# Wide attention heads: scores from fp32 queries and keys on 64 array rows each, in place of stacked bf16 parts

## The diff under test

The fp32 queries and keys are kept in a new tile `QK` (three pairs deep, two sides), written by the rope itself. The scores of a head come from one fp32 matmul on its own 64 partitions, so the two heads of a pair use rows 0 to 63 and 64 to 127 of the array, each into its own bank. `row` goes from four bf16 matmuls to two fp32, `col` from six bf16 (and two for the maxima) to two fp32 (and the same two). The split steps, their casts and residuals, the stacking DMAs and the spill and reload of the normed rows go away.

```diff
-        A, B = ([sb(f"{x}{u}", [128, k, 2, L], BF16) for u in range(2)] for x, k in (("A", 3), ("B", 2)))
+        self.QK = sb("QK", [128, 3, 2, L])
...
-        self.OUTT, self.TA = [sb("OUTT", [128, L])], sb("TA", [128, 2, L])
+        self.OUTT, self.TA = [sb("OUTT", [128, L])], sb("TA", [128, L])[:, :]
...
-        self.split_steps(m // 8 + 2, 3 * d + 2)
+        if d == 2 and m // 8 + 2 < 8:
+            self.qk(m // 8 + 2, 1)
...
+    def head(self, j, side, h):
+        return self.QK[64 * h:64 * h + 64, j % 3, side, :]
...
             elif kind == "row":
-                t, q, u = step[3], step[4], j % 3
-                pe.wait_ge(self.stack_in, self.stacked(2 * (j + 1)))
+                t, q = step[3], step[4]
+                pe.wait_ge(self.rope_done, 2 * (j + 1))
                 r.empty(pe, step)
                 for h in range(2):
-                    for K in (self.KA, self.KB):
-                        ins = pe.matmul(ps[:, 512 * h:512 * h + 512], self.QA[u][:, h, t * 128:(t + 1) * 128],
-                                        K[u][:, h, 512 * q:512 * q + 512], start=K is self.KA, stop=K is self.KB)
+                    ins = pe.matmul(ps[:, 512 * h:512 * h + 512], self.head(j, 0, h)[:, t * 128:(t + 1) * 128],
+                                    self.head(j, 1, h)[:, 512 * q:512 * q + 512], start=True, stop=True)
                 ins.then_inc(*r.fill(step))
...
-                pe.wait_ge(self.late_in, 128 * (j + 1))
                 r.empty(pe, step)
                 for h in range(2):
-                    for K, Q in ((self.KA, self.QA), (self.KB, self.QA), (self.KC, self.QB)):
-                        pe.matmul(ps[:, 512 * h:512 * h + 512], K[u][:, h, t * 128:(t + 1) * 128], Q[u][:, h, qs],
-                                  start=K is self.KA, stop=False)
+                    pe.matmul(ps[:, 512 * h:512 * h + 512], self.head(j, 1, h)[:, t * 128:(t + 1) * 128],
+                              self.head(j, 0, h)[:, qs], start=True, stop=False)
...
-            elif kind == "sp_hi":
-                k = n(*step)
-                s.wait_ge(self.rope_done, k)
...
-                s.activation(self.split(k)[0], self.TA[:, 0, :], ACT.Copy).then_inc(self.cast_done, 1)
...
-            elif kind == "sp_r1":
-                v.wait_ge(self.rope_done, n(*step))
-                v.wait_ge(self.cast_done, 3 * n(*step) - 2)
-                v.tensor_tensor(self.YV, self.TA[:, 0, :], self.split(n(*step))[0], ALU.subtract).then_inc(self.res_done, 1)
```

More of the change, by code:

```diff
@@ L866, in __init__ @@
         self.gv_d = dram("s_gv", (128, 8, 128), F32)
-        self.xn_d = dram("s_xn", (128, L), F32)
         self.gt_d = dram("s_gt", (3, 128, L), BF16)
@@ L873, in __init__ @@
         self.WT0 = self.WO[1][:, 0:2, :]
[L874 to L879, removed]
         tile = lambda u: flat(c.Y[:, u * NT:(u + 1) * NT, :])
@@ L882, in __init__ @@
         self.CSN = tile(2), tile(3)
-        parts = A[0][:, :, :, :].rearrange("p a h n -> p (a h) n")[:, 0:3, :]
+        parts = self.QK[:, 0, :, :].rearrange("p a n -> p (a n)").bitcast(BF16)[:, 0:3 * L].rearrange("p (a n) -> p a n", a=3)
         self.DF, self.DR, self.DP = (self.RT, self.PA[0][:, :]), (self.Y0, self.PA[1][:, :]), (self.GT, parts)
[L885 to L888, removed]
         self.f = flat(self.XN[:, :, :])
@@ L903, in __init__ @@
                      "gt_mid", "gt_res", "gt_lo", "gates_out", "gv_out", "raw_done", "swap_in", "turn_done",
-                     "rope_done", "cast_done", "res_done", "stack_in", "late_in", "wt_in", "spill_out", "wf_in", "xn_in", "wq_in", "wv_in", "gvj_in", "v_done", "mm_done", "m_s", "m_v", "m_in", "values_done",
+                     "rope_done", "wt_in", "wf_in", "wq_in", "wv_in", "gvj_in", "v_done", "mm_done", "m_s", "m_v", "m_in", "values_done",
                      "add_done", "o_done", "recip_done", "ot_done", "gs_in", "wo_in", "onto_done", "outt_done", "aff_done",
@@ L917, in order @@
         self.qk_first(0)
-        first, second = ([(kind, 0, 0, side) for kind in self.SPLIT] for side in range(2))
-        out.extend(first[0:2])
         self.qk_first(1)
-        out.extend(first[2:] + second)
         out.append(("gate", 0, 0))
@@ L925, in order @@
                 [("top_d", 0, 0, 0), ("gv_store", 0), ("gates_of", 0, 0), ("gates_first", 0)]]
-        split = [(kind, 0, 1, side) for side in range(2) for kind in self.SPLIT]
         for i in range(16):
@@ L930, in order @@
                 out.extend(tops.pop(0))
-            if i % 2 == 1 and 3 <= i < 13:
-                out.append(split.pop(0))
             if i == 13:
@@ L975, in turn @@
             next(rows, None)
-        self.split_steps(m // 8 + 2, 3 * d)
         if due(self.BCAST):
@@ L985, in turn @@
                     out.append(("keep", *self.pair(k), i // 8))
-        self.split_steps(m // 8 + 2, 3 * d + 1)
         h, x = part(self.SUMS)
@@ L1010, in norm_pieces @@
             self.out.append((k, b))
-            if k == "norm_out":
-                self.out.append(("spill", b))
             yield
@@ L1039, in qk @@
                 self.out.append(("weights_q", *self.pair(k + 1)))
-    SPLIT = ("sp_hi", "sp_r1", "sp_mid", "sp_r2", "sp_lo")
     def qk_first(self, side):
@@ L1046, in qk_first @@
             self.out.append(("weights_q", 0, 1))
[L1048 to L1060, removed]
     def v(self, k):
@@ L1139, in sync @@
             kind, b = step[0], step[1]
[L1140 to L1143, removed]
+            if kind == "f_load":
                 sp.wait_ge(self.rope_done, 16)
@@ L1146, in sync @@
                 sp.dma_start(self.WF2, W["s_w2"]).then_inc(self.wf_in, 16)
[L1147 to L1151, removed]
             elif kind == "gate_store":
@@ L1186, in sync @@
                 for q, o in ((0, 16), (16, -16), (64, 16), (80, -16)):
-                    sp.dma_start(self.TA[q:q + 16, 1, :], self.YV[q + o:q + o + 16, :]).then_inc(self.swap_in, 16)
+                    sp.dma_start(self.TA[q:q + 16, :], self.YV[q + o:q + o + 16, :]).then_inc(self.swap_in, 16)
             elif kind == "max_t":
@@ L1356, in tensor @@
             elif kind == "col":
-                q, t, u, qs = step[3], step[4], j % 3, slice(512 * step[3], 512 * step[3] + 512)
+                t, qs = step[4], slice(512 * step[3], 512 * step[3] + 512)
                 pe.wait_ge(self.m_in, 96 * (self.turns(b, j) + 1))
-                pe.wait_ge(self.late_in, 128 * (j + 1))
                 r.empty(pe, step)
                 for h in range(2):
-                    for K, Q in ((self.KA, self.QA), (self.KB, self.QA), (self.KC, self.QB)):
-                        pe.matmul(ps[:, 512 * h:512 * h + 512], K[u][:, h, t * 128:(t + 1) * 128], Q[u][:, h, qs],
-                                  start=K is self.KA, stop=False)
+                    pe.matmul(ps[:, 512 * h:512 * h + 512], self.head(j, 1, h)[:, t * 128:(t + 1) * 128],
+                              self.head(j, 0, h)[:, qs], start=True, stop=False)
                 for h in range(2):
@@ L1504, in scalar @@
                 r.filled(s, step)
-                if k > 1:
-                    s.wait_ge(self.cast_done, 3 * (k - 1))
+                if k > 3:
+                    s.wait_ge(self.swap_in, 64 * (k - 3))
                 s.activation(self.YV, ps, ACT.Copy, scale=1.0 if step[3] else 0.125).then_inc(self.raw_done, 1)
-            elif kind == "sp_hi":
-                k = n(*step)
-                s.wait_ge(self.rope_done, k)
-                if k > 2:
-                    s.wait_ge(self.stack_in, self.stacked(k - 1))
-                    s.wait_ge(self.late_in, 64 * (k - 1))
-                s.activation(self.split(k)[0], self.TA[:, 0, :], ACT.Copy).then_inc(self.cast_done, 1)
[L1515 to L1520, removed]
             elif kind == "max_t":
@@ L1678, in vector @@
                     r.filled(v, step)
[L1679 to L1682, removed]
+                if j > 2:
+                    r.filled(v, ("col", 0, j - 3, 1, 7))
+                v.scalar_tensor_tensor(self.QK[:, j % 3, step[3], :], ps, 1.0 if step[3] else 0.125, self.CS[:, 0, :],
                                        ALU.mult, ALU.mult).then_inc(*r.take(step))
             elif kind == "qk2":
+                dst = self.QK[:, j % 3, step[3], :]
                 r.filled(v, step)
-                v.scalar_tensor_tensor(self.TA[:, 1, :], ps, 1.0 if step[3] else 0.125, self.CS[:, 1, :],
+                if step[3]:
+                    v.wait_ge(self.rope_done, 1)
+                v.scalar_tensor_tensor(self.TA, ps, 1.0 if step[3] else 0.125, self.CS[:, 1, :],
                                        ALU.mult, ALU.mult).then_inc(*r.take(step))
@@ L1689, in vector @@
                 r.taken(v, step)
-                v.tensor_tensor(self.TA[:, 0, :], self.TA[:, 0, :], self.TA[:, 1, :], ALU.add).then_inc(self.rope_done, 1)
-            elif kind == "sp_r1":
-                v.wait_ge(self.rope_done, n(*step))
```

(18 more changed lines are left out.)

## What the kernel has to compute

```python
q = _rope(jnp.einsum('bsd,hdp->bhsp', x, Wq))
k = _rope(jnp.einsum('bsd,hdp->bhsp', x, Wk))
gv = _gate(x, Wsel_v)                                  # top 2 of 8 experts, by head
v = jnp.einsum('bsd,bhse,hedp->bhsp', x, gv, Wv)
att = jax.nn.softmax(jnp.einsum('bhsp,bhtp->bhst', q, k) / np.sqrt(P), axis=-1)   # P = 64
o = jnp.einsum('bhst,bhtp->bhsp', att, v)
go = _gate(x, Wsel_o)
return jnp.einsum('bhsp,bhse,hepd->bsd', o, go, Wo)
```

## Baseline

| what | value |
|---|---|
| measured | 1699.16 us |
| profiled execution, slowest core | 1696.2 us (8 cores: 1674.8 to 1696.2) |
| busy: PE / DVE / ACT / POOL | 1413.6 / 1111.5 / 678.8 / 588.1 us |
| wide-head stage, 560 to 1130 us: PE busy, granted clock | 568.25 us, 1.00 |
| 300 to 400 us: PE busy, granted clock | 52.45 us, 0.79 |
| 420 to 470 us: PE busy, granted clock | 39.41 us, 0.86 |

### One profiled run, no edit

How to read it: one execution, slowest core, us unless ns; L and a number is a source line. 1 busy time by engine, 2 the same in 40 slices (tenths; PEclk the granted TensorE clock), 3 DMA queues, 4 the chain that set the end, 5 groups by cost and what they waited for, 6 DMA issues and landing times.

```text
span 1696.2 us, 18099 instructions; the slowest of 8 cores (1674.8 to 1696.2 us)
## 1 busy us (share of the span) xinstructions
PE 1413.6 (83%) x5658; PEld 558.6 (33%) x5658; DVE 1111.5 (66%) x1477; ACT 678.8 (40%) x1063; POOL 588.1 (35%) x347
## 2 busy tenths in 40 slices
PE   4778787545788999999999999999438997499779
PEld 1223233221323333333333333333313442222256
DVE  1788889748787777677676766867448761396012
ACT  5576665231323323223232322241414666237623
POOL 1566667611274544554443643463030000000000
PEclk9899999976899999999999999999769999679879
DMA  3566766441212312213031221010063000500000
GB/s 107 104 132 136 136 143 146 128 103 47 46 47 53 92 38 47 63 33 76 21 77 32 49 62 58 1 36 19 1 161 123 2 2 3 112 1 1 1 1 7
DMA packets 60892, 103.73 MB, mean 61 GB/s; under 512 B 12800, under 2 KB 19592, under 8 KB 60264
## 3 DMA queue, kind: packets, MB, share of 16 engines
q1 hardware_dynamic: 60800, 102.57, 25.4%
HBM read 68.99 MB, written 8.65 MB: 46 GB/s over the span
## 4 chain that ended last, share of the span: by engine, by line
PE 60%; DVE 14%; issue 8%; ACT 4%; DMA 2%; POOL 2%; SPq 2%; DVEq 0%; POOLq 0%; ACTq 0%
PE ps L1363 9%; PE ps L1381 6%; PE ps L1408 6%; PE ps L1349 6%; PE ps L1340 5%; PE ps L2373 5%; PE ps L2345 4%; PE ps L2326 4%; DVE ps L689 2%; PE ps L1367 2%; PE ps L2686 2%; DVE n_MX L2507 2%; PE ps L2695 2%; PE ps L1333 2%; DVE s_MX L1721 1%
## 5 line engine op out<-in xcount | busy, mean ns | idle before, releaser
L1954 POOL TENSOR_TENSOR s_PA<-s_PA,shared 128x1024 f32<-128x1024 f32 x96 | 233.9, 2436 | 110.9 <-ACT shared L1540 104.0
L1540 ACT ACTIVATE shared<-ps 128x1024 f32<-128x1024 f32 x128 | 131.1, 1025 | 272.7 <-PE ps L1367 269.3
L2507 DVE TENSOR_REDUCE n_MX<-ps 128x1 f32<-128x512 f32 (+1 forms) x320 | 172.9, 601 | 68.3 <-PE ps L2326 49.3
L1721 DVE TENSOR_REDUCE s_MX<-ps 128x2 f32<-128x1024 f32 x128 | 150.6, 1217 | 52.5 <-PE ps L1349 52.4
L747 POOL TENSOR_TENSOR m_PR<-m_HH,m_CS 128x512 f32<-128x512 f32 x128 | 160.8, 1268 | 64.0 <-issue 27.8
L2442 ACT ACTIVATE n_P<-ps 128x512 f32<-128x512 f32 (+2 forms) x320 | 148.3, 536 | 66.5 <-PE ps L2348 43.8
L518 PE MATMUL ps<-m_PR,ident 128*128 128x512 f32 x256 | 140.2, 635 | 18.0 <-POOL m_PR L747 17.5
L1349 PE MATMUL ps<-s_A 128*128 128x512 bf16 x384 | 103.1, 418 | 40.0 <-DMA s_A<-XTB 22.9
L1713 DVE TENSOR_TENSOR XTB<-ps,s_GVJ 128x1024 f32<-128x1024 f32 x64 | 78.2, 1222 | 82.5 <-PE ps L1340 80.8
L1408 PE MATMUL ps<-s_OG,s_WO 128*128 128x512 f32 x256 | 126.5, 616 | 0.7 <-DVE s_OUTT L1765 0.5
L1381 PE MATMUL ps<-shared,s_V 128*64 128x512 f32 x512 | 124.1, 605 | 0.0
(11 more groups left out here) (370 smaller groups left out, 2267.7 us busy)
## 6 DMA issues: line engine op xcount, KB each, us to landing
m_CS<-m_rows_c SPq DMA_DIRECT2D x128, 256.0 KB, 4.8
s_A<-XTB SPq DMA_DIRECT2D x72, 128.0 KB, 2.3
m_BS<-m_rows_c SPq DMA_DIRECT2D x20, 256.0 KB, 7.2
s_WV<-in_s_v SPq DMA_DIRECT2D x8, 512.0 KB, 4.1
s_WO<-in_s_o SPq DMA_DIRECT2D x8, 512.0 KB, 4.1
g_w<-in_g_w SPq DMA_DIRECT2D x2, 2048.0 KB
s_TA<-XTB SPq DMA_DIRECT2D x56, 64.0 KB, 2.3
Y<-XTB SPq DMA_DIRECT2D x28, 128.0 KB, 2.3
```

Source lines behind the costliest of these rows:

```text
L1721: v.tensor_reduce(self.MX[:, q, :, t], ps.rearrange("p (h n) -> p h n", h=2), AX.X, ALU.max, negate=True).then_inc(*r.take(step))
L1954: g.tensor_tensor(PA, PA, P, ALU.add).then_inc(self.add_done, 1)
L2507: v.tensor_reduce(self.MX[:, q, hh, hp, t:t + 1], r.ap((*step, hh))[:, 0:width], AX.X, ALU.max).then_inc(*r.take((*step, hh)))
```

## Forecast, written ahead of the run

The prediction took TensorE to bound the stage of the wide heads: 52 rounds save 109 us and the opening some 20 us, so 1699 - 129 = 1570 us. It predicted 1572 us, range 1540 to 1625 us.

## On the chip

Faster: a run takes 4.9% less time than it did.

The changed kernel takes 1615.04 us in the median (1612.65 to 1625.65), against 1698.14 us for the kernel before (1694.66 to 1708.43): ratio 0.9508, 95% interval 0.9463 to 0.9552, or 83 us less. The ratio compares only runs in which no die was held up by a lower granted clock, so it differs a little from the quotient of the two medians. The forecast was 1572 us, range 1540 to 1625.

A forecast was written before the change was run, and what follows sets the result against it.

The forecast's parts named there:

- That TensorE bounds the stage: Stage of the wide heads: TensorE sets the pace, busy 568.25 of 570 us; VectorE has 409.56 us.
- That the two heads overlap on their halves of the array: Score matmuls: two fp32 matmuls on separate array halves run together, a pair costing 0.5 to 0.6 us.
- the price of an fp32 matmul: Score matmuls: a full-array fp32 matmul was taken to cost 0.43 us, read from four in 1.72 us.
- the prediction's evidence for the overlap: Trace before the change: bf16 pair on 64 rows each 0.32 us, not 0.43; eight fp32 on 64 columns 1.87, not 3.44.
- The number of rounds: Stage of the wide heads: its 570 us were counted as 52 rounds, giving -109 us.
- The alternative of the prediction: Score matmuls: halves do not overlap, a round gains only about 1.1 us, ending near 1622 us; no chance of its own.
- The forecast's way to slower: Rounds: halves run in turn, granted clock drops to 0.79, a round takes 12.5 us, kernel 1757; slower by over 1%: 0.02.
- The opening: Start of the wide-heads stage: casts, residuals and stacking copies ahead of the first scores go, giving some 20 us.
- New waits on VectorE: Rounds: new waits on PSUM readers take 0.2 us from each round's gain, VectorE working about 80% of the time.

## Afterwards

### Why the direction was right and the size was not

The main cause is that TensorE spends less time on the scores: the matmuls for one tile of scores take less of its array's time. In the stage of the wide heads TensorE is busy nearly all the time, and the change takes 72 us of busy time from it (693.0 to 620.6 us over the 64 rounds on core 3), while the rounds shrink from 708.2 to 637.9 us. With the fp32 score matmuls alone, and all splits, copies and waits of before kept, the kernel took 1653.8 us, 44 us less than before; with the splits and copies removed but the old number of bf16 matmuls kept, it took 1677.1 us, 21 us less; both together gave 83 us.

**That TensorE bounds the stage** was right. With VectorE relieved of the splits but the matmul count unchanged, the rounds stayed at 708.1 us; the stand-in operands of that run kept TensorE busy 7 us longer, so a gain of up to about that size is not ruled out.

**That the two heads overlap on their halves of the array** was right, and it decides the sign. With all score matmuls on rows 0 to 63 the kernel took 1833.4 us, 218 us more than the changed kernel and 135 us more than the kernel before. The Trainium skill, "TensorE: Matmul & The Clock Gate", Part 3, The mechanism, says that matmuls in different row groups of the array run at the same time. The trace agrees: the pair of fp32 matmuls takes 0.86 us (1.06 behind a full-array matmul), and 1.72 us on one half.

**The step that failed is the price of an fp32 matmul.** The prediction read "four in 1.72 us" as four full-array matmuls of 0.43 us, and expected a pair on separate halves to take 0.5 to 0.6 us. The four records were two matmuls. Every fp32 matmul leaves two records of 0.43 us, as the counts show: 512 records for 256 matmuls in the program. It takes 0.86 us, four times the 0.215 us of a bf16 matmul (six in 1.29 us). The Trainium skill, "FP8 and Floating Point Precision", TensorE Precision Notes, counts four passes through the array for true fp32. This case's trace agrees, 0.86 = 4 x 0.215. So a pair of heads costs 0.86 to 1.06 us where 0.5 to 0.6 was put in, and two `row` tiles (scores with queries on the partitions) cost 1.72 us where 1.1 was put in. The round in the trace lost 1.20 us (10.99 to 9.79) and not 2.1. The same miscount stood in the prediction's evidence for the overlap, "eight fp32 on 64 columns take 1.87, not 3.44": those were four matmuls of 0.86 us, which also add up to 3.44, so the conclusion held.

Take 0.215 us, the time of one bf16 matmul, as a unit. A `row` tile went from four units to four (two fp32 matmuls of four units each, side by side) and gained almost nothing (1.83 to 1.72 us for two tiles). A `col` tile (scores with keys on the partitions) went from six units to four (1.29 or 1.40 us to 1.06 or 0.86), and the pair for the maxima behind it from 0.32 to 0.22. The two `col` tiles with their maxima thus give 0.97 of the 1.20 us of a round, the `row` tiles 0.11, and the `bcast` pair that follows them, also 0.32 to 0.22, another 0.10.

**The number of rounds was too small in the sum,** which made the error look smaller. It took 52 rounds, those of 560 to 1130 us, and so got 109 us; the stage has 64 (8 pairs of heads with 16 `col` tiles each, two in a round). With all 64, the same 2.1 us a round would have made 134 us, and the forecast about 1545 us. The rounds gave 70 us. That the forecast of 1572 us lay only 43 us off is in part luck.

**The alternative of the prediction, that the halves do not overlap and the time is 1622 us, came near the time for a false reason.** It was priced with the same 0.43 us. Without overlap the kernel measured 1833.4 us. The measured 1615 us lies in the upper part of the range, next to this wrongly priced case. The forecast's way to slower (halves one after the other, and a lower clock, 1757 us) would not have needed the clock.

**The opening,** where the splits and copies stood ahead of the first scores, was forecast at some 20 us and gave 22: from the first projection to the first `row` scores 26.1 us became 14.4, from there to the first `col` scores 73.2 became 62.5 (core 3). It belongs to the splits and copies: with the fp32 matmuls but the splits kept, these were 26.8 and 73.4 us; with the splits gone and the old matmul count, 14.1 and 62.3.

**New waits on VectorE** were taken at 0.2 us a round, since VectorE would be busy about 80% of the time. It was busy 73%, and TensorE idled 15.2 us in the 64 rounds before and 17.3 after, 0.03 us a round more. With the splits kept beside the fp32 matmuls VectorE was busy 79%, TensorE idled 26.7 us and the rounds took 658.0 us. So the two parts of the change do more in the rounds together (70 us) than alone (50 us for the fp32 matmuls, and none measured for the missing splits). Of the 20 us between, 9.4 are less idle time of TensorE, nearly all of it waiting for VectorE, and 10.7 are shorter busy time for the same records, at a granted clock of 0.99 instead of 0.98. That the lower clock followed from the waits was not tried. In the medians the same gain shows as 83 us against 44 + 21, a difference about as large as the scatter of the runs.

### What to carry to other kernels

Count matmuls in the program and records in the trace before dividing a busy time by a count: here an fp32 matmul left two records, and the price per matmul was out by a factor of two. Count the rounds of a stage in the program, too, and do not take them from the stretch that was looked at. For a choice between bf16 parts and fp32, compare the time on the array: here one fp32 matmul cost four bf16, so it pays only where two can share the array or more than four bf16 matmuls go away. Relieving an engine that is not the bottleneck was worth little in the rounds alone (nothing measured, at most some 7 us), and 20 us beside the change that shortened TensorE's work.

### What the runs showed of the hardware

A change between full-array and half-array matmuls seems to have a price of its own. The first fp32 pair on halves behind a full-array matmul took 1.06 us, the next 0.86; the bf16 pair of the maxima between full-array bf16 matmuls took 0.32 us, between half-array matmuls 0.22. The differences, 0.20 and 0.10 us, are about the durations of one weight load of each kind (182 to 190 ns fp32, 92 to 98 ns bf16); that they are the cause was not tried.

Single cores showed stretches at a lower granted clock while TensorE had work: on core 6 of the changed kernel, records of 0.43 us took 0.53 in 704.9 to 708.6 us at a granted clock of 0.81, and its rounds took 652.3 us against 637.9 on core 3. Core 6 set the time of that execution. What lowered the clock there is open.
